# A graph-transformer block on one core: the first heads scored from the projections, the prologue reordered, offset products in pieces amid identity products, and attention's banks used in the last two iterations

## The edit

- The first four heads of group 0 (both sequences) are scored straight from `proj`, in four matmuls of 32 rows for each half instead of one of 128 from `stack`; `stack` isn't filled for them. Their first two score steps move from the end of iteration 0 to its step 12.
- In iteration 0 and 1 the layernorm's transposes and the projections change their steps; the split of QK2 and QK3 of group 0 moves into iteration 1, and VectorE normalises before it splits wq.
- The offset products of w1 are made in four pieces, and that of bv with wo in one, in iteration 1 in place of the end of iteration 0.
- w1 is loaded by the sync queue; its low parts are split in halves, and wo's and w2's rounding moves from ScalarE to GpSimd in iterations 1 and 2. The raw weights lie in other tiles, the second half of w2 is loaded later.
- Identity products (`stay_warm`), whose results nobody reads, are added in the prologue and in steps 4 to 9 of iteration 1.
- In iterations 17 and 18, where there is no attention, W2_0, LN2T0, LN2T1 and W2_1 use the banks of scores and transposes, and the second layer's pieces run in two lots of 16 at steps 2 and 8.

```diff
+CLOSING = {"W2_0": 3, "LN2T0": 4, "LN2T1": 5, "W2_1": 6}
+PARTS = ((0, 2), (0, 3), (1, 2), (1, 3))
+CLOSING_PIECES = (0, 0, 16, 0, 0, 0, 0, 0, 16, 0, 0, 0, 0, 0, 0, 0)
+WARMING = 14
-    def bank(self, name):
-        return DENSE[name][0]
+    def bank(self, j, name):
+        return CLOSING[name] if j > self.groups and name in CLOSING else DENSE[name][0]
...
-        dense = [psum(f"dense{i}") for i in range(DENSE_BANKS)]
+        dense = [psum(f"dense{i}") for i in range(DENSE_BANKS)] + score_bank + pt_bank
...
+        def ln1_slot(j):
+            return 5 if j == 1 else 7
+        def qk_slot(j):
+            return 12 if j == 2 else 10
...
             sp.dma_start(adj_u8[:], adj_dram[:, 0:TILES]).then_inc(adj_in, 16)
+            load_weight(sp, "w1", w1)
...
             def fill_stack(j, c):
-                wait(sp, scores_ready, STEPS * (j - 1) + 8 * (c + 1))
+                if (j, c) == (0, 0):
+                    return
+                if (j, c) != (1, 0):
+                    wait(sp, scores_ready, STEPS * (j - 1) + 8 * (c + 1))
...
+            def stay_warm(bank, count):
+                for _ in range(count):
+                    pe.matmul(bank[:, 0:P], ident[:], ident[:], start=True, stop=True)
+
+            pe.wait_ge(ident_ready, 2)
+            stay_warm(score_bank[1], WARMING)
             pe.wait_ge(cols_in, 16)
             beta_product(pv_bank, "wq", 0, BE1, qk_mm)
             beta_product(pv_bank, "wk", KC, BE1, qk_mm)
-            pe.wait_ge(ident_ready, 2)
+            stay_warm(score_bank[1], WARMING // 4)
...
+                wait(pe, max_ready, 2 * (STEPS * a + t - 1))
+                if (a, c) == (0, 0):
+                    if t == 0:
+                        wait_read(pe, 0, "QK0")
+                        wait_read(pe, 0, "QK1")
+                    for q in range(QT):
+                        for r, (of_q, of_k) in enumerate(PARTS):
+                            last = pe.matmul(score_bank[t % 2][:, S * q:S * q + S],
+                                             proj[HD * g:HD * g + HD, 0, of_q, S * b + P * q:S * b + P * q + P],
+                                             proj[HD * g:HD * g + HD, 0, of_k, S * b:S * b + S], start=(r == 0),
+                                             stop=(r == 3))
+                    last.then_inc(scores_ready, 1)
+                    return
...
+                if j == 0 and t == 8:
+                    stay_warm(score_bank[1], WARMING // 2)
+                if j == 1 and 4 <= t < 10:
+                    wait_read(pe, 0, "QK2")
+                    stay_warm(dense[1], WARMING // 4)
...
-                    if j == 0 and t == 11:
+                    if j == 0 and t == 12:
                         beta_product(pt_bank[0], "wv", 0, BE1, bv_mm)
+                        stay_warm(score_bank[1], WARMING // 3)
+                        scores(0, 0)
+                        scores(0, 1)
+                    if j == 1 and t == 4:
+                        fold_v_offset()
+                    if j == 1 and t in (1, 2, 3, 4):
+                        beta_product(pv_bank, "w1", H, BE2, b1_mm, range(2 * (t - 1), 2 * t))
...
-                if j == 0:
-                    pe.wait_ge(w_in["wo"], 16)
-                    pe.wait_ge(bv_spread, 1)
-                    for k in range(KC):
-                        last = pe.matmul(pt_bank[1][:, 0:H], bv_wide[:, k, :], raw["wo"][:, k, :],
-                                         start=(k == 0), stop=(k == KC - 1))
-                    last.then_inc(bo_mm, 1)
-                    beta_product(dense[2], "w1", 0, BE2, b1_mm)
...
-            split_weight("wq")
             for t in range(TILES):
                 ln1_normalise(0, t)
+            split_weight("wq")
             split_weight("wk")
...
+                    if j == 1 and t in (0, 1):
+                        lower_w1(1, t)
+                    if j == 1 and t == 5:
+                        split_wo()
+                    if j == 1 and t in (8, 11):
+                        split_w2((t - 8) // 3)
+                    if j == 2 and t in (9, 12):
+                        split_w2(2 + (t - 9) // 3)
```

More of the change, by code:

```diff
@@ L52, in units @@
         return [n for n, (_, back) in DENSE.items() if self.has(j, back)]
-    def bank(self, name):
-        return DENSE[name][0]
+    def bank(self, j, name):
+        return CLOSING[name] if j > self.groups and name in CLOSING else DENSE[name][0]
     def uses(self, j, name, back=0):
[L59 to L62, removed]
+        i = j - back
+        bank = self.bank(i, name)
+        before = sum(self.bank(k, n) == bank for k in range(i) for n in self.units(k))
+        units = self.units(i)
+        return before + sum(self.bank(i, n) == bank for n in units[: units.index(name) + 1])
 def wait(engine, semaphore, count):
@@ L212, in gnn_block @@
         stored = [sem(f"stored{b}") for b in range(GB)]
-        filled = [sem(f"filled{i}") for i in range(DENSE_BANKS)]
-        read = [sem(f"read{i}") for i in range(DENSE_BANKS)]
+        filled = [sem(f"filled{i}") for i in range(len(dense))]
+        read = [sem(f"read{i}") for i in range(len(dense))]
         def run(body):
@@ L219, in run, with bank_of, chunks_of @@
                 body(j)
+        def ln1_slot(j):
+            return 5 if j == 1 else 7
+        def qk_slot(j):
+            return 12 if j == 2 else 10
         def wait_filled(engine, j, unit, back=0):
-            wait(engine, filled[plan.bank(unit)], plan.uses(j, unit, back))
+            wait(engine, filled[plan.bank(j - back, unit)], plan.uses(j, unit, back))
         def wait_free(engine, j, unit):
-            wait(engine, read[plan.bank(unit)], plan.uses(j, unit) - 1)
+            wait(engine, read[plan.bank(j, unit)], plan.uses(j, unit) - 1)
         def wait_read(engine, j, unit, back=0):
[L228 to L234, removed]
+            wait(engine, read[plan.bank(j - back, unit)], plan.uses(j, unit, back))
+        def bank_of(j, unit):
+            return dense[plan.bank(j, unit)]
+        def chunks_of(j, unit):
+            return bank_of(j, unit)[:].rearrange("p (k s) -> p k s", k=KC)
         def load_weight(engine, name, w):
@@ L239, in stack_head, with stack_count, probs_t_free @@
         def stack_head(engine, c, g, r):
-            parts = (slice(0, 3, 2), slice(0, 4, 3), slice(1, 3, 1), slice(1, 4, 2))[r]
+            of_q, of_k = PARTS[r]
+            parts = slice(of_q, of_k + 1, of_k - of_q)
             engine.dma_start(stack[HD * r:HD * r + HD, :, 4 * c + g].bitcast(F32),
                              proj[HD * g:HD * g + HD, c, parts].bitcast(F32)).then_inc(stacked[2 * c + g // 2], 16)
+        def stack_count(pair, groups):
+            return 16 * STACK_DMAS * (groups - (pair < 2))
         def of_quad(quad):
             return quad % GB, quad // GB
+        def probs_t_free(engine, a, t):
+            if a == 0 and t == 3:
+                engine.wait_ge(w_lo_ready["w1"], 2 * KC)
+            if a == 0 and t == 7:
+                engine.wait_ge(w_lo_ready["wv"], KC)
+                engine.wait_ge(bv_mm, 1)
         def wait_hid_lo(engine, group, f):
@@ L261, in _, with load_w2 @@
             sp.dma_start(adj_u8[:], adj_dram[:, 0:TILES]).then_inc(adj_in, 16)
+            load_weight(sp, "w1", w1)
             sp.dma_start(bo_all[:], bo_row.partition_broadcast(P)).then_inc(rows_in, 16)
             sp.dma_start(b2_all[:], b2_row.partition_broadcast(P)).then_inc(rows_in, 16)
-            for half in range(2):
+            def load_w2(half):
                 sp.dma_start(raw_w2[half], w2.rearrange("(c p) n -> p c n", p=P)[:, FC // 2 * half:FC // 2 * (half + 1)]
                              ).then_inc(w_in["w2"], 16)
+            load_w2(0)
             def store(j, b):
@@ L297, in body @@
                     store(j, 0)
+                if j == 1:
+                    sp.wait_ge(w1_gained, KC)
+                    sp.wait_ge(b1_mm, 4)
+                    load_w2(1)
                 if plan.has(j, 1):
@@ L317, in _, with beta_product @@
         def _(pe):
-            def beta_product(bank, name, column, beta, done):
+            def beta_product(bank, name, column, beta, done, blocks=None):
                 pe.wait_ge(w_in[name], 16)
-                for m in range(split[name][0].shape[2] // P):
+                for m in blocks or range(split[name][0].shape[2] // P):
                     for k in range(KC):
@@ L475, in dense_first, with dense_second, fold_v_offset @@
                     turn_norm2(j, t - 5)
-                if plan.has(j, 0) and t in (10, 11):
-                    project(j, t - 10)
-            def dense_second(j, t, pieces):
+                if plan.has(j, 0) and t - qk_slot(j) in (0, 1):
+                    project(j, t - qk_slot(j))
+            def dense_second(j, t):
+                pieces = MLP_PIECES if plan.has(j, 1) else CLOSING_PIECES
                 if plan.has(j, 3):
-                    for n in range(pieces, pieces + MLP_PIECES[t]):
```

(110 more changed lines are left out.)

115 lines of the change are left out of this document (59 added, 56 removed).

## What the kernel has to compute

```python
# x: (32, 256, 256) f32, adj: (32, 256, 256) bool; 8 heads of 32, feed-forward width 1024
nx = layernorm(x) * ln1_g + ln1_b
q, k, v = (nx @ W + b, split into heads, for (Wq, bq), (Wk, bk), (Wv, bv))
scores = einsum('bqhd,bkhd->bhqk', q, k) / sqrt(32)
attn = softmax(where(adj, scores, -1e9))
x = x + (attn @ v) @ Wo + bo
nx = layernorm(x) * ln2_g + ln2_b
out = x + gelu(nx @ W1 + b1) @ W2 + b2
```

## Baseline

| | before |
|---|---|
| time, median of 3 | 895.07 us (893.6 to 895.23) |
| profiled execution, its own time | 895.91 us |
| its span | 894.1 us |
| TensorE matmuls busy | 856.0 us (96%) |
| VectorE / ScalarE / GpSimd busy | 75% / 66% / 58% |
| granted TensorE clock, mean | 0.987 of full |
| chain that ended last | TensorE 90% |

### One profiled run, no edit

The page is one execution under the profiler, slowest core; times in us unless marked ns, Lnnn a source line. Parts: engine busy times, 40 slices in busy tenths (PEclk is TensorE's granted clock), DMA queues, the critical chain, the costliest instruction groups (busy, mean ns, idle before and its releaser), DMA issues.

```text
span 894.1 us, 19371 instructions
## 1 busy us (share of the span) xinstructions
PE 856.0 (96%) x6332; PEld 732.6 (82%) x6332; DVE 666.6 (75%) x2203; ACT 592.8 (66%) x1577; POOL 516.8 (58%) x784
## 2 busy tenths in 40 slices
PE   5688799999999999999999999999999999999988
PEld 5666588898888879888887988888798888879877
DVE  3477778696977869697786969778696977868643
ACT  2476768586776858676685867667576767768511
POOL 2456566574656657465665747555664756557522
PEclk9699999999999999999999999999999999999999
DMA  6918281625437172544617254461725446171000
GB/s 206 194 37 191 70 188 49 160 61 150 116 87 180 49 175 56 143 113 106 162 48 186 63 143 94 115 152 51 186 66 136 95 116 151 34 189 39 25 25 24
DMA packets 78211, 99.07 MB, mean 111 GB/s; under 512 B 18208, under 2 KB 45088, under 8 KB 78112
## 3 DMA queue, kind: packets, MB, share of 16 engines
q1 hardware_dynamic: 76240, 94.93, 43.3%
q10 hardware_dynamic: 1872, 2.90, 1.1%
HBM read 22.29 MB, written 8.39 MB: 34 GB/s over the span
## 4 chain that ended last, share of the span: by engine, by line
PE 90%; DVE 3%; DMA 2%; SPq 2%; issue 1%; ACT 1%; POOL 0%; ACTq 0%; DVEq 0%
PE dense L334 40%; PE dense L400 21%; PE pt_bank L366 12%; PE score_bank L351 7%; PE pv_bank L383 7%; PE dense L420 2%; SPq L242 2%; PE dense L411 1%; DMA stack<-proj 1%; DVE probs L697 1%; DMA probs<-in_wq 1%; DVE norm L766 1%; ACT probs L559 0%; DMA x_mid<-in_x 0%; DVE proj L736 0%
## 5 line engine op out<-in xcount | busy, mean ns | idle before, releaser
L907 POOL TENSOR_SCALAR probs<-probs,row_inv 128x256 f32<-128x256 f32 x512 | 247.3, 497 | 210.2 <-DVE row_inv L703 207.3
L559 ACT ACTIVATE probs<-probs,neg_max 128x256 f32<-128x256 f32 x512 | 256.2, 503 | 48.2 <-DVE neg_max L697 44.9
L697 DVE CUSTOM_DVE_ANT_0 probs<-score_bank,mask_add 128x256 f32<-128x256 f32 x512 | 194.5, 416 | 65.6 <-PE score_bank L351 63.4
L954 POOL TENSOR_TENSOR hid_lo<-hidden,hid_hi 128x512 fp32r<-128x512 f32 x80 | 107.3, 1348 | 108.9 <-DVE hid_hi L778 108.9
L366 PE MATMUL pt_bank<-ident,probs 128*128 128x128 f32 x1024 | 157.7, 277 | 3.0 <-POOL probs L907 2.5
L400 PE MATMUL dense<-w_hi,hid_hi 128*128 128x256 f32 x512 | 153.7, 300 | 3.6 <-DVE x_mid L747 2.8
L569 ACT COPY probs_t<-pt_bank 128x512 f32<-128x512 f32 x160 | 93.9, 587 | 89.2 <-PE pt_bank L366 87.9
L400 PE MATMUL dense<-w_hi,hid_lo 128*128 128x256 f32 x512 | 144.2, 282 | 0.0
L400 PE MATMUL dense<-w_lo,hid_hi 128*128 128x256 f32 x512 | 144.0, 281 | 0.0
L778 DVE CAST hid_hi<-hidden 128x512 fp32r<-128x512 f32 x128 | 85.3, 677 | 72.8 <-ACT hidden L614 72.0
L366 PEld LDWEIGHTS pt_bank<-ident,probs 128*128 128x128 f32 x1024 | 119.2, 141 | 23.3 <-issue 7.9
(11 more groups left out here) (95 smaller groups left out, 1715.4 us busy)
## 6 DMA issues: line engine op xcount, KB each, us to landing
stack<-proj SPq DMA_DIRECT2D x504, 128.0 KB, 2.5
norm<-in_x SPq DMA_DIRECT2D x16, 512.0 KB, 3.9
x_mid<-in_x SPq DMA_DIRECT2D x32, 256.0 KB, 2.9
out<-x_mid SPq DMA_DIRECT2D x32, 256.0 KB, 2.6
adj_u<-in_adj SPq DMA_DIRECT2D x16, 128.0 KB, 2.6
probs_t<-in_w ACTq DMA_DIRECT2D x1, 1024.0 KB, 12.8
stack<-proj ACTq DMA_DIRECT2D x8, 128.0 KB, 4.9
x_mid<-in_w SPq DMA_DIRECT2D x1, 512.0 KB, 11.3
```

The costliest lines, as they stand in the source:

```text
L559: nc.scalar.activation(probs[:, t % 4, q, :], probs[:, t % 4, q, :], ACT.Exp, bias=neg_max[:, t, q:q + 1], scale=-1.0, accum_out=row_sum[: ...
L697: nc.vector.tensor_tensor_reduce(probs[:, t % 4, q, :], score_bank[t % 2][:, S * q:S * q + S], mask_add[:, QT * b + q, :], -SCALE, HUGE, A ...
L907: last = nc.gpsimd.tensor_scalar(probs[:, t % 4, q, :], probs[:, t % 4, q, :], row_inv[:, t, q:q + 1], 1.0, ALU.mult, ALU.mult)
L954: nc.gpsimd.tensor_tensor(hid_lo[:, f, :], hidden[:, f % HIDDEN_RING, :], hid_hi[:, f, :].bitcast(F32), ALU.subtract).then_inc(hid_lo_by_p ...
```

## Forecast, written ahead of the run

TensorE was taken to set the pace from about 44 us on, with waits only at the two ends. The terms 16.5 - 5 - 1 + 3 = 13.5 us took 895.07 to 881.5 us, range 874 to 889.

## Measured

Faster: a run takes 1.5% less time than it did.

| | before | after |
|---|---|---|
| time, median | 894.34 us (893.39 to 895.23) | 881.55 us (879.5 to 881.95) |
| ratio | | 0.9853, 95% interval 0.9832 to 0.9873 |
| profiled execution, its own time | 895.91 us | 879.5 us |
| its span | 894.1 us | 877.7 us |

The change takes 13.1 us off by the ratio (0.0147 of 894.34) and 12.8 by the two medians. Ratios in this document leave out slow executions, which are over 1.5% longer than the shortest of the same kernel.

What follows compares the result with a forecast made beforehand.

Steps and rivals of the forecast that it cites:

- First scores 16.5 us earlier: Start: first scores near 20.5 us instead of 37.0, by scoring the first heads from the projections, earlier normalising and identity products.
- The wait for the copies: Start: 13.3 us between the first key projection's split (23.7 us) and first scores (37.0), with a 7.30 us landing, goes.
- The 1.4 us for normalising before wq's split: Start: normalising before splitting wq brings the projections forward by 1.4 us, as two wq splits of 1.38 us stood ahead.
- The 2 us for a higher clock in the first two projections: Start: projections of some 2.8 us each at low clock, 1.4 at full; identity products may return up to 2 us.
- The first attention iteration 5 to 6 us longer: From first scores to first output projection, 39 us before: +5 for added TensorE work; GpSimd's splits may cost 1 more.
- 12 us of added TensorE work, 7 of it absorbed: First attention iteration: w1 offsets 3.6, v offset 1.0, scores 4.3, identity products 3; idle time and half-clock stretch absorb 7.
- The 1 us for GpSimd's larger share of the weight splits: A possible cost of 1 us from GpSimd's larger share of the weight splits, counted in the sum.
- nearly never idle from 44 us on: From about 44 us TensorE sets the pace, so starting its steady work earlier shortens the whole.
- The end 3 us shorter: End: separate banks let sixteen second-layer pieces fill waits of 2.8 and 0.9 us; counted as 3 us.
- The way to the other side: Clock falls in new start, late stack copies delay ninth score step: first attention iteration 17 us longer, 897 us; slower 0.03.

## Looking back

### Why the prediction was right

The forecast was 881.5 us in 874 to 889, by a sum of -16.5 (earlier first scores), +5 and +1 (more work in the first attention iteration) and -3 (the end). Measured: 881.55. The direction and the mechanisms at both ends were right; the exact hit is partly luck. The traces give -18.7, +13.0 and -6.1 for these terms, and -4.4 that no term forecast.

- **Main cause of the 13.1 us.** TensorE waits less at the two ends: its idle time falls from 38.1 to 12.8 us, though it works 8.9 us more. With the closing banks and piece lots alone the kernel took 887.71 us, a ratio of 0.9933, which is 6.0 us. With the first heads scored from the copies again, and all else of the change kept, it took 884.93 us, a ratio of 0.9894, so direct scoring is worth 3.7 (2.0 by the traces). The remaining 3.4 lie in the rest of the new first iterations and were not isolated as a whole; with the projections of iteration 2 alone put back two steps, that iteration took 50.0 us instead of 47.3 in the trace, and by the ratio the kernel 2.1 us longer, which its interval doesn't tell from nothing. Nothing changes in between: iterations 3 to 16 take 718.5 and 718.3 us.
- **First scores 16.5 us earlier: right, with its parts off.** They came at 18.3 us instead of 37.0 in the change's profiled execution, 18.7 earlier, and at 21.3 to 22.5 in the profiles of three runs with the same program up to there, 14.5 to 15.7 earlier. The wait for the copies went as forecast. The 1.4 us for normalising before wq's split came only in the first of these: its first projection started at 13.4 us instead of 15.0, in the other three at 15.0 to 16.2. The 2 us for a higher clock in the first two projections came there too (3.0 us together instead of 5.7), in the others 4.3 to 4.6. With no identity products they took 4.8.
- **The first attention iteration 5 to 6 us longer: mis-sized, it was 13.0.** I counted 12 us of added TensorE work, 7 of it absorbed. By the chain's rows some 20 were added: w1's pieces 4.6, the fold 1.1, identity products 4.1, six direct scores 8.1 against about 2 from the stack, 1 for the first two, and 3.0 for the projections QK2 and QK3, which I left out: they used to run inside the wait for the copies, and once that wait is gone they stand on the path. The other 7 were indeed absorbed, 4.4 of them by idle time: TensorE idled 6.4 us of this stretch before and 1.9 after. The 1 us for GpSimd's larger share of the weight splits isn't seen apart in any run. About 2 of the 20 come from running scores and w1 pieces at half clock (2.00 and 1.48 us instead of 1.14, 1.80 instead of 0.98).
- **What I didn't forecast: iteration 2 is 4.4 us shorter.** I held TensorE to be nearly never idle from 44 us on, but it is busy for 55.1 of the 68 us from 44 to 112 us in the kernel before, and I passed over the line that moves iteration 2's projections two steps on. At the old step TensorE stands 2.1 us before them, since the split of the transposed layernorm isn't read yet; and in the profiled execution of before the clock then fell to half. Another profile with the same code in iteration 2 and a full clock took 1.5 us less (50.2 instead of 51.7). The stretch with the idle time, in the kernel before (us, length, busy us of PE, PEld, DVE, ACT, POOL, granted clock, DMA share, GB/s):

```profile
44.00:112.00 68.00, 55.08 (x405) 41.48 (x404) 51.10 (x207) 48.56 (x155) 38.74 (x69) 0.95 0.41 101
```

- **The end 3 us shorter: mis-sized, it was 6.1 in the trace and 6.0 in device time.** Waits of 2.8, 0.9 and 0.8 us go, of which I missed the last and discounted the rest; and 0.3 stays, which makes 4.2; with the first wait the fall of the clock goes too (granted 0.83 from 850 to 860 us before, 1.00 in the same part after). A mean of 0.83 over 10 us is 3.4 us at half clock, which by estimate costs 1.7 of the other 1.9.
- **The way to the other side, a fall of the clock in the new start, was real, though not by the late copies that were named with it.** TensorE ran at half clock from 28 to 38 us in the kernel after, and from about 29 to 60 us in an execution of it without the later identity products, whose first output projection came at 78.8 us instead of 70.3. Of those 8.5 us, 3.0 lie before the first scores. Executions of that kernel lay 12.6 us apart (875.4 to 888.0). With all identity products kept and only iteration 2's projections put back, one execution of four took 896.0 us, with half clock from about 31 to 61 us. That is near the 897 us that the forecast named for this way.

The Trainium skill, page "TensorE: Matmul & The Clock Gate", section "What's actually happening", has the clock at the lower level by default and released by activity, lowered again when the engine idles. In the kernel before, the falls at 98.7 us behind 2.1 us of idling and at 853 us, 1.0 us after a wait of 2.8, agree; the fall at 30.4 us comes 0.4 us after the engine went idle, behind 3.6 us of one-column products. The fall at 28 us in the kernel after doesn't agree by the busy rows (8.00 of 8 us busy), though from 23 to 27 us TensorE did only products of one column and of 32 rows. What in that work makes the chip lower the clock, and what ends the stretch, stays open. Full identity products added there did not prevent the fall, and the time went up to 885.32 us, though in its profile 3.0 us of the delay lie before the first scores, ahead of the added products.

### What to carry to other kernels

When a wait goes, ask what work ran inside it: here 3 us of projections and the offset products of w1 (3.6 us then, 4.6 in pieces) had been free behind the copies and landed on the path, so an 18.7 us earlier start became 5.7. In a pipeline whose middle is bound by one engine (here 51.8 us for iteration 3 in both kernels), read the trace at one marker of each iteration; the difference table shows at once that only the ends moved. PSUM banks that fall idle in the last iterations are a cheap gain: 6 us for a choice of banks and an order of pieces. And where executions of one kernel differ by more than the effect that is looked for, compare the parts of the traces: in three profiles here the first scores stand 3 to 4 us later than in the change's, and the line that was edited comes only behind them.

### What the runs showed of the hardware

- The granted clock in the rows isn't always the rate at which matmuls run. In the kernel before it reads 1.00 from 16 to 20 us, where matmuls of 512 columns start 0.43 us apart; from 24 us on they start 0.23 apart. The timeline of TensorE in the kernel before:

```profile
16.46 0.63 PE L334 MATMUL dense<-norm_hi,wq_hi 128*128 128x512 f32 x1
16.89 0.63 PE L334 MATMUL dense<-norm_lo,wq_hi 128*128 128x512 f32 x1
```

  The same page of the Trainium skill, section "Seeing it yourself", warns that the clock's trace events are unreliable; this agrees.
- VectorE's splits of wq and GpSimd's mask slow each other, and which of them pays differs from run to run. Where the mask took 2.40 us, the two splits of wq took 0.88; where it took 1.21, they took 1.66. The two splits of wk took 2.59 us beside two of GpSimd's gain products in the run with the copies, and 0.88 in the kernel after. The second costs TensorE's first projection 1.6 us (15.0 instead of 13.4). It then stands idle for 2.6 us before it instead of 0.7, and the granted clock falls to 0.50 at about 16 us, so the first scores come 3.0 us later (21.3 instead of 18.3). Of the profiles with this order of work the kernel after is the only one of the first kind; which kind its other executions were isn't recorded. Timelines of the kernel after and of the one without late identity products, which are the same program up to there:

```profile
9.66 0.88 DVE L743 SCALAR_TENSOR_TENSOR wq_lo<-probs,cols,wq_hi 128x256 fp32r<-128x256 f32 x2
9.84 2.40 POOL L1044 TENSOR_SCALAR mask_add<-adj_u 128x1024 f32<-128x1024 uint8 x1 [1.58 <-DVE norm L838]
```

```profile
9.60 1.66 DVE L742 SCALAR_TENSOR_TENSOR wq_lo<-probs,cols,wq_hi 128x256 fp32r<-128x256 f32 x2
9.77 1.21 POOL L1043 TENSOR_SCALAR mask_add<-adj_u 128x1024 f32<-128x1024 uint8 x1 [1.58 <-DVE norm L837]
```

  The Trainium skill, page "SBUF — State Buffer", section "SBUF: two separate sides", says that these two engines share one pair of ports, locked for a whole instruction by whichever starts first, also against a VectorE operation with two inputs in SBUF; that one of the two pays agrees. But in both timelines the first split starts before the mask, by 0.18 and 0.17 us, and once the mask pays and once the splits, so the order of starts doesn't tell which.
- Direct scores of 32 rows and 256 columns take no less than full ones: eight take 1.14 us, 0.14 each, where the two of 128 rows take 0.12 each start to start (0.24 us for two in the chain).
